# Another queue for the table fill, and a float32 first product in the node groups of a graph layer

**Profile.** One profiled execution on the slowest core, in us unless ns is written; L12 is line 12 of the kernel. 1 busy time (PEld: TensorE's weight loads), 2 busy tenths in 40 slices (PEclk: granted clock), 3 DMA queues, 4 the chain that ended last, 5 costly groups with the idle time before them and its releaser, 6 DMA issues.

```text
span 1315.3 us, 26011 instructions
## 1 busy us (share of the span) xinstructions
PE 1076.5 (82%) x5566; PEld 833.3 (63%) x5566; DVE 1131.8 (86%) x5128; ACT 915.2 (70%) x1967; POOL 1127.2 (86%) x1192
## 2 busy tenths in 40 slices
PE   0047777624049999999999999999999999999998
PEld 0047766623037777777777777777777777777775
DVE  1089999926069999999999999999999999999992
ACT  0044444412039888889898888888888888888885
POOL 5777777786659999999999999999999999999995
PEclk9998788866559999999999999999999999999999
DMA  8996545533221222222222222322222222222221
GB/s 306 415 328 120 98 92 96 106 32 29 22 59 62 84 82 86 80 87 77 91 74 93 72 96 72 96 72 96 72 96 72 96 72 96 72 95 72 90 70 41
DMA packets 85986, 130.31 MB, mean 99 GB/s; under 512 B 20318, under 2 KB 34023, under 8 KB 85944
## 3 DMA queue, kind: packets, MB, share of 16 engines
q1 hardware_dynamic: 58280, 90.79, 21.7%
q0 software_dynamic: 20864, 12.85, 7.0%
q10 hardware_dynamic: 6800, 26.22, 5.0%
HBM read 71.47 MB, written 58.30 MB: 99 GB/s over the span
## 4 chain that ended last, share of the span: by engine, by line
DVE 57%; issue 24%; POOL 7%; ACTq 5%; DMA 3%; PE 3%; ACT 1%; DVEq 1%; SPq 0%; POOLq 0%
DVE raw L768 6%; POOL aggregate_table L377 6%; DVE z L825 6%; DVE w L799 6%; DVE raw L792 5%; DVE raw L743 5%; ACTq L441 5%; DVE y L727 4%; DVE x L738 3%; DVE mv L756 3%; DVE mv L781 3%; DMA aggregate_table<-sums,where_i 2%; DVE mv L806 2%; DVE same L622 2%; DVE ws L686 1%
## 5 line engine op out<-in xcount | busy, mean ns | idle before, releaser
L497 ACT ACTIVATE hT<-ps_h,bf_all 128x512 f32<-128x512 f32 x392 | 270.8, 692 | 7.1 <-PE ps_h L889 1.1
L393 POOL TENSOR_TENSOR hT_lo<-hT,hT_hi 128x512 fp32r<-128x512 f32 x196 | 246.3, 1277 | 3.3 <-ACT hT_hi L502 3.3
L425 POOL TENSOR_SCALAR xn<-x,r,nb 128x128 f32<-128x128 f32 x392 | 206.0, 537 | 19.8 <-POOL nb L419 19.8
L377 POOL DMA_INDIRECT aggregate_table<-sums,where_i x100 | 166.7, 1667 | 56.0 <-issue 28.9
L904 PE MATMUL ps_y<-hT,wf 128*128 128x512 f32 x392 | 200.4, 593 | 1.3 <-ACT hT L497 1.3
L410 POOL TENSOR_TENSOR r<-var,neg_half 128x8 f32<-128x8 f32 x98 | 162.6, 1660 | 18.0 <-DVE var L762 8.5
L889 PE MATMUL ps_h<-xT_hi,wf_hi 128*128 128x512 f32 x392 | 170.9, 436 | 1.0 <-DVE xT_lo L751 1.0
L825 DVE SCALAR_TENSOR_TENSOR z<-w,r,tab 128x128 f32<-128x128 f32 x392 | 119.4, 363 | 49.5 <-DMA tab<-aggregate_table 49.3
L889 PE MATMUL ps_h<-xT_lo,wf_hi 128*128 128x512 f32 x392 | 155.3, 396 | 0.0
L889 PE MATMUL ps_h<-xT_hi,wf_lo 128*128 128x512 f32 x392 | 154.5, 394 | 0.0
L502 ACT ACTIVATE hT_hi<-ps_h,bf_all 128x512 fp32r<-128x512 f32 x196 | 134.2, 684 | 0.0
(11 more groups left out here) (122 smaller groups left out, 2848.5 us busy)
## 6 DMA issues: line engine op xcount, KB each, us to landing
aggregate_table<-fill_rows ACTq DMA_DIRECT2D x25, 1024.0 KB, 19.8
xn<-x_dram SPq DMA_DIRECT2D x98, 256.0 KB, 2.9
tab<-aggregate_table SPq DMA_DIRECT2D x98, 256.0 KB, 2.7
out_dram<-y SPq DMA_DIRECT2D x98, 256.0 KB, 2.0
dst_row_i<-dst_dram SPq DMA_DIRECT2D x24, 256.0 KB, 3.6
attr<-edge_attr_dram SPq DMA_DIRECT2D x24, 256.0 KB, 4.4
aggregate_table<-sums,where_i POOLq DMA_INDIRECT x100
xs<-x_dram,src_i POOLq DMA_INDIRECT x64, 6.5
```

Of the source, the lines that this page charges most:

```text
L377: nc.gpsimd.indirect_dma_start(table, bass.IndirectOffsetOnAxis(where_i[k][0:parts, j:j + 1], 0), sums[k][0:parts, j, :], None, compute_op ...
L393: nc.gpsimd.tensor_tensor(hT_lo[:, c, :], hT[:, c, :], hT_hi[:, c, :].bitcast(f32), ALU.subtract).then_inc(n_gelu_lo, 1)
L425: last_xn2 = nc.gpsimd.tensor_scalar(xn2[g.slot(2)][:, j, :], x2[g.slot(2)][:, j, :], r3[:, j:j + 1], nb3[:, j:j + 1], ALU.mult, ALU.add)
L497: nc.scalar.activation(hT[:, c, :], ps_h[c % 3][:, :], ACT.Gelu, bias=bf1_all[:, c:c + 1]).then_inc(n_gelu, 1)
```

**Starting point.**

| what | before |
|---|---|
| time, median of three runs | 1318.81 us |
| time of the profiled execution | 1317.18 us |
| its span | 1315.3 us |
| busy over the span: TensorE, VectorE, ScalarE, GpSimd | 82%, 86%, 70%, 86% |
| busy from 420 to 1300 us (880 us): TensorE, VectorE, ScalarE, GpSimd | 867.88, 860.41, 778.24, 814.01 us |
| granted TensorE clock from 420 to 1300 us | 1.00 |
| DMA share from 0 to 140 us and from 420 to 1300 us | 0.84 and 0.25 |
| first of ScalarE's work in the edge stage begins at | 69.03 us |
| starts of GpSimd's gathers, first to second-last of the 64, before and after 72.61 us | 1.25 us and 1.37 us apart |
| waits of GpSimd's scatters for VectorE's row numbers (60 to 420 us) | 5.6 us in 3 waits |
| first z of the node stage, after the table load, at | 371.70 us |

**Computes.**

```python
h = relu(layernorm(x))                       # outer norm, no parameters
xn = layernorm(h, g1, b1)
msg = relu(xn[src] + edge_attr)
aggr = segment_sum(msg, dst, num_segments=N)
z = (1.0 + eps_gin) * xn + aggr
a = relu(z @ Wg1 + bg1) @ Wg2 + bg2          # Wg1, Wg2: 128 x 128
x1 = h + a
f = gelu(layernorm(x1, g2, b2) @ Wf1 + bf1) @ Wf2 + bf2   # 128 -> 512 -> 128
out = x + x1 + f
```

**Modification.** SyncE issues the 25 fill transfers after the first four edge loads, with at most four in flight (four semaphores in place of one); ScalarE issues the edge loads from step 4 on, each pair when the buffer has been read; the weights are loaded right behind the fill. In the node groups `zT` is one float32 copy, and `z @ Wg1` is one float32 matmul in place of three fp32r ones; the low part `zT_lo` on VectorE and the high and low parts of `Wg1` are gone, and what waited for `zT_lo` waits for `zT`.

```diff
+        zT = sb("zT", [P, ROWS])
-        zT_hi = sb("zT_hi", [P, ROWS], f32r)
-        zT_lo = sb("zT_lo", [P, ROWS], f32r)
...
+            def fill_table(part):                      # on SyncE
+                if part == 0:
+                    sp.wait_ge(fill_ready, 1)
+                if part >= FR:                         # FR = 4
+                    sp.wait_ge(table_filled[part % FR], 16 * (part // FR))
...
+            for s in range(ER):                        # ER = 4
+                load_edges(sp, s)
+            for part in range(FILL_PARTS):
+                fill_table(part)
+            load_weights()
-            load_edges(0)
-            load_edges(1)
-            for s in range(2, STEPS):
-                load_edges(s)
-                if s == 9:
-                    load_weights()
...
         def _(act):
-            act.wait_ge(fill_ready, 1)
...
-            for part in range(FILL_PARTS):
...
+                    if s + ER < STEPS:                 # in the edge step, after dst_row
+                        act.wait_ge(es_row, s + 1)
+                        act.wait_ge(es_attr, s + 1)
+                        load_edges(nc.scalar, s + ER)
...
-                    nc.scalar.activation(zT_hi[:, :], ps_zy[:, :], ACT.Copy).then_inc(n_zT, 1)
+                    nc.scalar.activation(zT[:, :], ps_zy[:, :], ACT.Copy).then_inc(n_zT, 1)
...
-                    nc.vector.tensor_tensor(zT_lo[:, :], ps_zy[:, :], zT_hi[:, :].bitcast(f32), ALU.subtract).then_inc(n_zlo, 1)
...
-                    pe.wait_ge(n_zlo, g.done())
+                    pe.wait_ge(n_zT, g.done())
...
-                    nc.tensor.matmul(ps_a[:, :], wg1_hi[:, :], zT_hi[:, :], start=True, stop=False)
-                    nc.tensor.matmul(ps_a[:, :], wg1_lo[:, :], zT_hi[:, :], start=False, stop=False)
-                    nc.tensor.matmul(ps_a[:, :], wg1_hi[:, :], zT_lo[:, :], start=False, stop=True).then_inc(n_psa, 1)
+                    nc.tensor.matmul(ps_a[:, :], wg1[:, :], zT[:, :], start=True, stop=True).then_inc(n_psa, 1)
```

More of the change, by code:

```diff
@@ L108, in gnn_layer @@
         wg1 = sb("wg1", [P, P])
-        wg1_hi = sb("wg1_hi", [P, P], f32r)
-        wg1_lo = sb("wg1_lo", [P, P], f32r)
         wg2 = sb("wg2", [P, P])
@@ L123, in gnn_layer @@
         SPREAD = 2
+        FR = 4
         src_i = sb("src_i", [P, STEPS, TILES], i32)
@@ L205, in gnn_layer @@
         params_in, weights_in, consts_set, ident_ready, prep = sem("params_in"), sem("weights_in"), sem("consts_set"), sem("ident_ready"), sem("prep")
-        bf1_folded, parts_ready, fill_ready, table_filled = sem("bf1_folded"), sem("parts_ready"), sem("fill_ready"), sem("table_filled")
+        bf1_folded, parts_ready, fill_ready, table_filled = sem("bf1_folded"), sem("parts_ready"), sem("fill_ready"), [sem(f"table_filled_{k}") for k in range(FR)]
         index_in, edge_in, gathered = sem("index_in"), [sem(f"edge_in_{k}") for k in range(ER)], [sem(f"gathered_{k}") for k in range(GR)]
@@ L217, in gnn_layer @@
         n_var1, n_var2, n_w, n_r12, n_h, n_z = (sem(n) for n in ("n_var1", "n_var2", "n_w", "n_r12", "n_h", "n_z"))
-        n_psz, n_zT, n_psa, n_aT, n_psg, n_x2, n_gelu_hi, n_gelu_lo, n_zlo = (sem(n) for n in ("n_psz", "n_zT", "n_psa", "n_aT", "n_psg", "n_x2", "n_gelu_hi", "n_gelu_lo", "n_zlo"))
+        n_psz, n_zT, n_psa, n_aT, n_psg, n_x2, n_gelu_hi, n_gelu_lo = (sem(n) for n in ("n_psz", "n_zT", "n_psa", "n_aT", "n_psg", "n_x2", "n_gelu_hi", "n_gelu_lo"))
         n_raw3, n_mv3, n_var3, n_r3, n_nb3, n_xn2, n_res = (sem(n) for n in ("n_raw3", "n_mv3", "n_var3", "n_r3", "n_nb3", "n_xn2", "n_res"))
@@ L257, in node_turns, with load_edges @@
                 period(*(group(t + k) if t + k < GROUPS else None for k in (4, 3, 2, 1, 0)))
+        def load_edges(eng, s):
+            k, parts = s % ER, parts_of(s)
+            first = s * ROWS
+            eng.dma_start(dst_row_i[k][0:parts, 0:parts * TILES],
+                          dst[first:first + parts * TILES].rearrange("(o n) -> o n", o=1).to_broadcast([parts, parts * TILES])).then_inc(edge_in[k], 16)
+            eng.dma_start(attr[k][0:parts, :, :], edge_attr[first:first + parts * TILES, :].rearrange("(p j) f -> p j f", j=TILES)).then_inc(edge_in[k], 16)
         block = ctx.enter_context(nc.Block())
@@ L285, in load_indices @@
                     sp.dma_start(there[0:LAST_P, STEPS - 1, :], vector[whole:EDGES].rearrange("(p j) -> p j", j=TILES)).then_inc(index_in, 16)
[L287 to L296, removed]
-            load_indices()
-            load_edges(0)
-            load_edges(1)
-            for s in range(2, STEPS):
-                load_edges(s)
-                if s == 9:
-                    load_weights()
+            def fill_table(part):
[3 more added lines that the diff above has]
+                    sp.wait_ge(table_filled[part % FR], 16 * (part // FR))
+                part_rows = TABLE // FILL_PARTS
+                there = table[part * part_rows:(part + 1) * part_rows, :].rearrange("(p r) f -> p (r f)", p=P)
+                runs = part_rows // P // FILL
+                sp.dma_start(there.rearrange("p (r n) -> p r n", r=runs),
+                             fill_rows[:, :].rearrange("p (o n) -> p o n", o=1).to_broadcast([P, runs, FILL * P])).then_inc(table_filled[part % FR], 16)
+            load_indices()
+            for s in range(ER):
[3 more added lines that the diff above has]
+            load_weights()
             def load_x(g):
@@ L371, in scatter_sums @@
                 if s == 0:
-                    pool.wait_ge(table_filled, 16 * FILL_PARTS)
+                    for r in range(FR):
+                        pool.wait_ge(table_filled[r], 16 * len(range(r, FILL_PARTS, FR)))
                 else:
@@ L435, in _ @@
         def _(act):
-            act.wait_ge(fill_ready, 1)
-            part_rows = TABLE // FILL_PARTS
-            runs = part_rows // P // FILL
-            for part in range(FILL_PARTS):
-                there = table[part * part_rows:(part + 1) * part_rows, :].rearrange("(p r) f -> p (r f)", p=P)
-                nc.scalar.dma_start(there.rearrange("p (r n) -> p r n", r=runs),
-                                    fill_rows[:, :].rearrange("p (o n) -> p o n", o=1).to_broadcast([P, runs, FILL * P])).then_inc(table_filled, 16)
             def edge_period(stat, message, rows):
@@ L700, in _ @@
                 nc.vector.tensor_copy(wf2_hi[:, c, :], wf2[:, c, :])
-            nc.vector.tensor_copy(wg1_hi[:, :], wg1[:, :])
             nc.vector.tensor_copy(ones[:, :], ones_f32[:, :])
@@ L706, in _ @@
                 nc.vector.tensor_tensor(wf2_lo[:, c, :], wf2[:, c, :], wf2_hi[:, c, :].bitcast(f32), ALU.subtract)
-            nc.vector.tensor_tensor(wg1_lo[:, :], wg1[:, :], wg1_hi[:, :].bitcast(f32), ALU.subtract)
             nc.vector.tensor_tensor(bg2_lo[:, :], bg2_rows[:, :], bg2_hi[:, :].bitcast(f32), ALU.subtract).then_inc(prep, 1)
@@ L908, in mlp_rows @@
                 if g.low + 3 < GROUPS:
-                    pe.wait_ge(n_zlo, g.after(3).done())
+                    pe.wait_ge(n_zT, g.after(3).done())
                 else:
@@ L920, in period @@
                     elif g.low >= 1:
-                        pe.wait_ge(n_zlo, g.done(back=1))
+                        pe.wait_ge(n_zT, g.done(back=1))
                     transposes(ps_zy, flat(z[g.slot(2)])).then_inc(n_psz, 1)
```

**Estimate beforehand.** It took TensorE to bound the node stage at a turn of about 9.2 us and GpSimd to set the edge stage's end. The node gain of 18.5 us and zero for the edge stage gave 1318.8 - 18.5, about 1300 us, range 1291 to 1309.

**Effect.** Change in run time: -1.3%.

The kernel after the change takes 1302.56 us (median of 4 runs, 1301.29 to 1303.39) against 1319.62 us before (4 runs): a ratio of 0.9873, 95% interval 0.9859 to 0.9887, 17 us less. The profiled execution has a span of 1300.9 us, 14.4 us less than the 1315.3 us before. That is less than 17 us because the execution profiled before took 1317.18 us, 2.4 us under the median, so what is summed up from the two traces carries an uncertainty of about that size.

A forecast was written before the change was run, and what follows sets the result against it.

The forecast's parts named there:

- the node groups: Node stage: the turn gets shorter by about 0.2 us, from 9.41 to 9.2 us; over 98 groups 18 to 19 us.
- the edge stage: Stage of gathers and scatters ahead of the node stage: gains and losses counted as zero, within 5 us.
- VectorE's low part, 0.67 us: Node stage: dropping zT_lo looks like a 0.67 us gain, not expected whole because TensorE becomes the limit first.
- TensorE waiting 0.25 us for the low part: Node stage, before yT's transposes: about 0.25 us wait plus three fp32r matmuls, 1.06 us, replaced by a 0.86 us float32 matmul.
- The prediction's 8.7 us for VectorE: Node stage: VectorE would need 9.41 - 0.67 = 8.7 us a turn after the change.
- GpSimd close behind: Node stage: GpSimd, with its short waits, comes to about 9.1 us a turn, close behind TensorE's 9.2 us.
- More edge loads share the DMA engines with the fill: Edge stage: more edge loads run beside the table fill, counted against the gain, without a size of its own.
- GpSimd's gathers next to a working VectorE: Edge stage: gathers issued 1.37 instead of 1.25 us apart, costing about 5 us over 40 gathers.
- The 5.6 us of waits of GpSimd's scatters for VectorE's row numbers: Edge stage: these 5.6 us of waits for row numbers are what can be won.

**Why the prediction was right, and where its steps were off.**

The kernel went from 1319.6 to 1302.6 us; 1300 was forecast, in a range of 1291 to 1309. Two of its terms were off in size and partly cancelled, which is luck: the node groups gained more than was counted, and the edge stage, counted at zero, lost some 5 us.

**Main cause, the node groups.** The gain is a shorter turn in the node stage, from one float32 product in place of three fp32r matmuls and the low part on VectorE. With this node part alone the kernel took 1296.9 us, 21.5 us less than before. A turn, the time from one of the 98 groups of nodes to the next, takes 9.22 us in place of 9.41. The prediction said that dropping VectorE's low part, 0.67 us, would not come through whole, because TensorE becomes the limit at 9.2 us. That held: the waits of TensorE's weight loads for GpSimd's normed rows, 24.9 us between 500 and 1200 us before, are gone; VectorE, which had no wait, now waits 0.78 us a turn for ScalarE; and the float32 matmul takes 0.85 us where the three fp32r matmuls and the wait ahead of them took 1.06. With 0.62 us of TensorE's work taken out besides (see below), the turn did get shorter. That TensorE reads as busy in 860.00 of 860 us is no proof by itself, since a run with a turn of 9.39 us reads the same. The term was sized 18.5 us and measured 20.7 us between the first z (the input of a node group's first product) and the end in the traces. The 9.41 us were one turn; the mean between 500 and 1200 us was 9.44 us before and is 9.20 us after.

**What held the turn before.** The prediction spoke of TensorE waiting 0.25 us for the low part. That wait is not what the 9.41 us need. Three spare statistics instructions on VectorE at the place of the low part (0.66 us), for which no engine waits, brought the turn back to 9.39 us and the time to 1321.5 us. The rows of the kernel before show the loop that this work stands in.

```profile
823.51 1.30 POOL L402 TENSOR_TENSOR res<-xn,x 128x512 f32<-128x512 f32 x1
...
823.82 1.00 DVE L762 SCALAR_TENSOR_TENSOR var<-var,mv 128x4 f32<-128x4 f32 x1
...
826.60 0.17 DVE L786 TENSOR_SCALAR var<-mv 128x4 f32<-128x4 f32 x1
...
826.85 1.01 POOL L417 TENSOR_TENSOR r<-var,neg_half 128x4 f32<-128x4 f32 x1 [0.29 <-DVE var L786]
...
832.90 1.31 POOL L402 TENSOR_TENSOR res<-xn,x 128x512 f32<-128x512 f32 x1
```

VectorE's variance instruction of 128x4 elements starts during GpSimd's residual sum (res) and ends with it, at 824.8 us. Then VectorE makes statistics, the low part and the third variance, which ends at 826.77; GpSimd, which has waited 0.29 us for it, goes through its own chain to the end of the next residual sum at 834.21. That is one turn, 9.4 us, and work on VectorE between the two points lengthens it. The Trainium skill, "SBUF — State Buffer", section "SBUF: two separate sides", says that VectorE, with two SBUF inputs, and GpSimd share a port pair that the one that comes first holds for its whole instruction. For this pair the trace agrees: the same instruction takes 0.16 us in the kernel after, where it starts at 829.92, only 0.07 us before the residual sum ends. By the recorded spans another pair doesn't behave so: VectorE's four z instructions, which read two SBUF tensors (824.73 for 1.22 us in the kernel after), lie wholly inside GpSimd's four normed rows (824.22 for 2.04 us), though these vary between 447 and 589 ns each.

The long variance instruction is not what costs. With the first small product cut to a single fp32r matmul it took 1.08 us in the mean, and the turn was 9.16 us, shorter than the 9.22 us with 0.16 us. What costs is that GpSimd waits for what VectorE does behind it.

The same spare work outside that loop, behind the third variance, was to be free by this account and cost 25.7 us (1328.2 us). There GpSimd waited for no other engine, but its four instructions that scale the normed rows went from 518 to 630 ns each, under VectorE's instruction w, which the spare work had moved. The sizes fit: GpSimd without waits went round in 9.16 us; 4 x 0.11 us more for the normed rows and 0.16 us less for the small instruction nb ahead of them (362 to 199 ns) give 9.44, and 9.46 was measured. So the loop is half of the account, and the other half is where VectorE's instructions fall against GpSimd's. What was not run is the reverse test, a low part that TensorE waits for and that stands outside the loop. That 0.66 us more on VectorE give the gain back at either place is shown. The prediction's 8.7 us for VectorE was also off: it is busy 624.91 of 700 us, 8.2 us of a turn. The variance instruction, 0.85 us shorter than before, is more than this difference.

**GpSimd close behind.** It was forecast at 9.1 us. With the small product cut to a single fp32r matmul, TensorE had 0.62 us less to do and the turn fell only to 9.16 us (1294.8 us), with GpSimd going round without waiting for another engine. With three quarters of GpSimd's low parts left out as well it fell to 8.69 us, and the kernel took 1256.7 us.

**The edge stage: the term that was mis-sized.** The prediction counted it as zero within 5 us. It cost 5.6 us (1302.6 against 1296.9 us with the node part alone), 4.7 us by the ratios of the two to the kernel before, and 6.3 us in the traces before and after. Each ratio is known to about 0.0015, 2 us, so it is some 5 us and not better known. Three parts of that step were off:

- "More edge loads share the DMA engines with the fill" stood there without a size. It was the main cost. The DMA engines are 96% busy until the fill has landed, so bytes moved ahead of its end delay it: 38.0 MB by 105 us in place of 33.9 MB by 93.6 us, both 362 GB/s. The first scatter waited 11.4 us for the fill and started 11.3 us later. With the later edge loads, the weights and the first rows of x put back behind the fill, the fill still on SyncE with four in flight, the first scatter started at 92.94 us and the kernel took 1294.6 us. The issuing engine and the four in flight are therefore not the cause. The Trainium skill, "DMA: Bandwidth & Descriptors", section "Specifications", puts the fabric's ceiling at 435 GB/s; the trace agrees in kind, with 411 to 415 GB/s from 20 to 80 us in the kernel after.
- GpSimd's gathers next to a working VectorE were to end 5 us later; the last one started 2.4 us later, and this was hidden under the wait for the fill.
- The 5.6 us of waits of GpSimd's scatters for VectorE's row numbers were to be won; 4.2 us of them are still there. After the change VectorE wrote the numbers of the tenth step at 116.7 us, long past those of the second, and the scatter of the second step at 117.64 us still shows a wait of 2.18 us with that name. Such a wait was for something else, the transfers of the step before it most likely. Of the 11.3 us, 5.0 were regained by the last step. Most of that is in the waits ahead of scatters that are named after row numbers or after earlier scatters, which fell from 23.9 to 19.2 us. Why they fell was not isolated.

**What to carry to other kernels.**

Before an engine is freed to start early, count the bytes that its early start will ask for: when the DMA engines are full and something waits for the last byte of a bulk transfer, every load that is moved ahead of it is a delay at the full rate. When work is taken from VectorE, look for the next limit in the same turn (here TensorE at 9.22 us and GpSimd at 9.16 us), and don't take what is then idle on VectorE as room to fill while GpSimd runs beside it. A wait with an engine's name in a profile is worth something only if that engine had in fact not yet been done. And a TensorE that reads as full, with the chain along it, is not yet the limit: look for what its weight loads wait for, and lighten one engine at a time.

**What the runs showed of the hardware that was not expected.**

- A VectorE instruction over 128x4 elements took 0.16 us or 1.01 us by its place against a GpSimd tensor operation of 1.3 us, and the turn of 9.16 us was the shorter one with 1.08 us in the mean, since GpSimd didn't wait for VectorE there.
- The stretching goes both ways: GpSimd's 128x128 scaling took 518 ns, and 630 ns when VectorE's w came to lie over it.
- Three statistics instructions, 0.66 us, cost 18.9 or 25.7 us over 98 groups, by where they stood in VectorE's order.
